# A decoder's self attentions: a recurrence with three terms instead of a position and a speed, three score banks, and a copy that changes engine

## The chip, the cores and the metric

The kernel runs on one core of a Trainium2 chip. The metric is the device time of one execution in microseconds (us). Five engines work from queues of their own and wait for each other by semaphores: TensorE (PE in the rows; PEld is its weight load), VectorE (DVE), ScalarE (ACT), GpSimd (POOL) and SyncE (SP, which here only issues transfers).

## The reference, cut to what matters

Four decoder layers run on x (4 batches, 512 tokens, 256 features): each has a self attention, a cross attention and a feed-forward part, and each of the twelve parts ends in `x = layernorm(x + part(x))`. The change touches the first self attention, and the machinery that the self attentions of layers 0, 1 and 3 share (layer 2 has a state-space scan instead). The first one, with 16 heads of 16 features, is:

```python
attn = causal_attention(layernorm(x)) @ out_w + out_b
x = x + attn
ctx = attn
xs = layernorm(x); vs = 0
def step(carry, _):
    xs, vs = carry
    u = tanh(ctx @ w_ctx + xs @ w_x + b_inl)
    vn = vs + DT * (u - xs - vs)          # DT = 0.1
    xn_ = xs + DT * vn
    return (xn_, vn), None
(xs, vs), _ = scan(step, (xs, vs), length=8)
x = x + xs
x = x + ffn(layernorm(x))
```

Layer 1 has a causal self attention with low-rank projections. Layer 3 has 16 heads of local attention (the 128 keys before a token) and 4 heads over 64 pooled chunks of the sequence, which count as a fifth set of four heads.

## The kernel before

All twelve parts run one after the other; each is a chain of stages, and a stage ends for all engines together. Activations stay in SBUF. PSUM has eight banks of 512 float32 columns for 128 partitions.

**The recurrence** (`recurrence_stage`, lines 1593 to 1663). `state`, `speed`, `rest`, `drive` and `u` hold features by tokens in float32, 1024 columns for each batch; `drive` is the part of the tanh's argument that stays the same. A turn is one step for one batch, in the order step by step and batch by batch: 8 steps of 4 batches, 32 turns. TensorE multiplies the state by `w_x` (line 1617: four products of 512 columns, which the rows count as eight, since each product shows twice). For batches 0 and 2 it first puts `drive` into the bank, by two products with the identity (line 1611), and ScalarE takes the tanh straight from PSUM (line 1659). For batches 1 and 3 VectorE adds `drive` (line 1631, `add_drive`) and ScalarE takes the tanh from SBUF (line 1663). Then VectorE makes speed (1638 in step 0, 1641 after it), state (1643) and, but for the last step, rest (1647), which is what is left of the speed without the next tanh. Afterwards `turn_back` transposes the state tile by tile and line 1584 adds it to x.

**The self attentions** (`self_attention_stage`, from line 2448). A group g is four heads of one batch: 16 groups in layers 0 and 1, 20 in layer 3. For each group:

- *Score items* (line 2613, masks 2616): scores with queries on the partitions, from which VectorE takes each row's maximum (line 2783). A causal group has six items, a local one four, a pooled one one. After the last, VectorE splits the negated maxima into three bfloat16 parts (lines 2766 to 2774).
- *negative* (line 2641): TensorE turns the parts, ScalarE copies them out of PSUM to `below` (line 2733), and SP writes them by three transfers into three more rows of the queries' stack `qs` (line 2565). `shifted` products of the group wait for these transfers.
- *shifted* units (lines 2660 and 2663): scores with keys on the partitions, the maxima already taken off. ScalarE takes the exponential (line 2723) into `ring`. A causal group has eleven units, a local one seven, a pooled one four.
- *values* (line 2681): the exponentials by v, in four sums, one for each step over the keys; the first step of a causal group has four units. ScalarE copies the finished bank to `held` (line 2728). One group later TensorE turns it (*output*, line 2632) and VectorE divides (lines 2808 and 2816).

The banks are used so: items (scores, output, and *pieces*, the projections of a coming batch) take turns in two slots of two banks each (0 to 3), and an item waits until VectorE has taken the one two places ahead. Shifted units alternate between banks 4 and 5, so a unit waits for the exponential two units back. Values and *negative* of a group share bank 6 or 7, by the group's parity.

The order of the work is one list, `plan`, built before the program, and TensorE, ScalarE and VectorE each go through it. While group g is under way it contains the score items of g + 2, *negative* of g + 1 and *output* of g - 1. In the first group of a batch ScalarE also issues the loads of the next batch's stacks (line 2742), after a wait for the stores of its pieces (line 2748).

## Time and profile before

| | |
|---|---|
| median of 3 runs | 6405.16 us (6396.51 to 6411.74) |
| the profiled execution | 6408.89 us |
| its span in the trace | 6407.2 us |
| PE busy | 4999.6 us, 78% of the span |
| DVE busy | 4003.5 us, 62% |
| ACT busy | 3175.6 us, 50% |
| POOL busy | 2594.7 us, 40% |

The shares are means over the whole span, whose stages have different bounds. The change touches four stretches: the self attention stages at about 82 to 335 us, 1814 to 2058 us and 4877 to 5164 us, and the recurrence at 401 to 545 us. A row of the timeline is start, duration, engine, line, operation, what it writes and reads, how many are merged in it, and in brackets how long the engine sat idle before it and what ended that. The end of a TensorE product is modelled, so start times are the better measure there.

### The profile page before, as it was taken

How to read it: one execution, taken by the hardware profiler on the slowest of the kernel's cores; microseconds unless marked ns; L12 is line 12 of the kernel's file. 1: busy time of each engine (PE TensorE's matmuls, PEld its weight loads, DVE VectorE, ACT ScalarE, POOL GpSimd, SP SyncE). 2: the span in 40 equal slices, each digit the busy share in tenths (PEclk: the TensorE clock that was granted, in tenths of full speed). 3: DMA queues.
4: the chain of work that ended last, by engine and by line, in shares of the span. 5: the costliest groups of instructions: out<-in, count | busy, mean ns of one | idle time of the engine just before them, and what ended most of it. 6: DMA issues, size and time to landing. Idle time of an engine off the chain costs nothing. (4 is left out here: it accounts for less than half of the span.)

```text
span 6407.2 us, 88542 instructions
## 1 busy us (share of the span) xinstructions
PE 4999.6 (78%) x28920; PEld 2687.3 (42%) x28975; DVE 4003.5 (62%) x13674; ACT 3175.6 (50%) x4742; POOL 2594.7 (40%) x1354
## 2 busy tenths in 40 slices
PE   5888899999578667677677666669966758888887
PEld 3444533333234344444444444446643433333325
DVE  4565444444445599999999999822354456666651
ACT  2422022222134499899899888812212313555561
POOL 1001155545420488888889887720022021000000
PEclk8999999999779687777677677679977868999998
DMA  4400100000052211101001100030004413222200
GB/s 86 72 1 0 35 11 11 1 1 1 4 86 36 65 31 28 36 25 33 27 25 28 32 14 14 9 90 1 1 14 81 67 35 76 42 52 42 42 11 27
DMA packets 175866, 206.78 MB, mean 32 GB/s; under 512 B 49380, under 2 KB 156652, under 8 KB 172012
## 3 DMA queue, kind: packets, MB, share of 16 engines
q1 hardware_dynamic: 136548, 139.15, 9.5%
q10 hardware_dynamic: 38856, 61.95, 5.7%
q8 instruction: 231, 3.78, 0.3%
q14 instruction: 231, 1.89, 0.1%
HBM read 144.68 MB, written 55.49 MB: 31 GB/s over the span
## 5 line engine op out<-in xcount | busy, mean ns | idle before, releaser
L1283 DVE MAX8 l_candidates<-psum 128x8 f32<-128x95 f32 (+1 forms) x4352 | 897.4, 253 | 131.6 <-PE psum L1097 130.8
L1110 PE MATMUL psum<-ident,l_probs 128*128 128x128 f32 (+1 forms) x3328 | 660.5, 356 | 363.9 <-ACT l_probsT L1200 338.1
L1013 POOL TENSOR_TENSOR l_below<-l_exps,l_signs 128x1601 f32<-128x1601 f32 x256 | 801.2, 3130 | 302.9 <-ACT l_signs L1216 296.8
L1020 POOL TENSOR_TENSOR l_probs<-l_exps,l_kept_signs 128x1601 f32<-128x1601 f32 x256 | 801.9, 3133 | 1.9 <-ACT l_kept_signs L1223 1.9
L1110 PEld LDWEIGHTS psum<-ident,l_probs 128*128 128x128 f32 (+1 forms) x3328 | 509.3, 184 | 552.5 <-ACT l_probsT L1200 440.7
L4035 ACT ACTIVATE l_ring<-psum 128x512 f32<-128x512 f32 (+1 forms) x832 | 460.6, 597 | 364.5 <-PE psum L3975 363.2
L4109 DVE TENSOR_REDUCE l_maxima<-psum 128x2 f32<-128x800 f32 (+1 forms) x512 | 482.3, 987 | 139.7 <-PE psum L3938 136.1
L1973 POOL TENSOR_TENSOR l_sums<-l_sums,l_ring 128x1024 f32<-128x1024 f32 x192 | 451.0, 2349 | 286.3 <-ACT l_ring L2091 284.9
L1097 PE MATMUL psum<-l_ks,l_qs 96*128 96x512 bf16 (+1 forms) x1024 | 321.1, 455 | 265.1 <-ACT l_exps L1243 264.4
L2091 ACT ACTIVATE l_ring<-psum 128x1024 f32<-128x1024 f32 (+1 forms) x208 | 213.1, 1024 | 614.9 <-PE psum L2053 614.9
L1243 ACT ACTIVATE l_exps<-psum,l_negmax 128x1601 f32<-128x1601 f32 x256 | 408.7, 1596 | 146.0 <-DVE l_negmax L1275 144.6
L1292 DVE MAX8 l_next_best<-l_below 128x8 f32<-128x1608 f32 x256 | 467.8, 1827 | 9.8 <-POOL l_below L1013 9.4
L1200 ACT ACTIVATE l_probsT<-psum 128x1024 f32<-128x1024 f32 (+1 forms) x512 | 435.1, 850 | 6.9 <-PE psum L1110 6.9
L1216 ACT ACTIVATE l_signs<-l_exps,l_edge_exp 128x1601 bf16<-128x1601 f32 x256 | 418.9, 1636 | 8.3
L1223 ACT ACTIVATE l_kept_signs<-l_exps,l_bound 128x1601 bf16<-128x1601 f32 x256 | 414.9, 1621 | 1.4 <-POOL l_probs L1020 1.4
L2723 ACT ACTIVATE l_ring<-psum 128x512 f32<-128x512 f32 (+1 forms) x480 | 262.5, 567 | 265.6 <-PE psum L2663 235.0
L2153 DVE TENSOR_REDUCE l_maxima<-psum 128x2 f32<-128x802 f32 (+1 forms) x256 | 244.7, 987 | 227.8 <-PE psum L2019 226.0
L2783 DVE TENSOR_REDUCE l_maxima<-psum 128x4 f32<-128x1024 f32 (+4 forms) x260 | 268.2, 1056 | 162.6 <-PE psum L2616 158.8
L3938 PE MATMUL psum<-l_ks,l_qs 96*128 96x400 bf16 (+1 forms) x1024 | 285.7, 363 | 56.3 <-DVE l_whole L4098 22.8
L3975 PE MATMUL psum<-l_qs,l_ks 99*128 99x512 bf16 (+1 forms) x832 | 300.9, 402 | 31.9 <-DMA l_qs<-l_below 29.4
L1312 DVE MATCH_REPLACE8 l_candidates<-l_first,l_candidates 128x34 f32<-128x34 f32 (+4 forms) x1536 | 324.9, 212 | 0.3
L1097 PEld LDWEIGHTS psum<-l_ks,l_qs 96*128 96x128 bf16 x1024 | 98.7, 117 | 457.4 <-ACT l_exps L1243 225.0
(627 smaller groups left out, 9286.2 us busy)
## 6 DMA issues: line engine op xcount, KB each, us to landing
l_ks<-l_k_parts SPq DMA_DIRECT2D x384, 50.0 KB, 2.0
l_ks<-l_k_parts SPq DMA_DIRECT2D x96, 200.1 KB, 7.0
l_ks<-l_k_parts ACTq DMA_DIRECT2D x54, 256.0 KB, 8.6
l_ctx_rows<-ctx_dram SPq DMA_DIRECT2D x8, 1536.0 KB
l_k_parts<-l_parts SPq DMA_DIRECT2D x90, 128.0 KB
l_qs<-l_q_parts ACTq DMA_DIRECT2D x36, 256.0 KB, 14.3
l_v_kept<-l_v SPq DMA_DIRECT2D x4, 1872.0 KB, 6.3
l_k_parts<-l_parts SPq DMA_DIRECT2D x24, 300.0 KB, 3.1
```

The source lines that it names most:

```text
L1013: pool.tensor_tensor(best.below[:, 0:M], best.exps[:, n % EXPS], bufs.signs[:], ALU.mult).then_inc(below_ready, 1)
L1020: pool.tensor_tensor(best.probs[:, n % 2], best.exps[:, n % EXPS], bufs.kept_signs[:], ALU.mult).then_inc(probs_ready, 1)
L1097: last = t_.matmul(core.psum[:, chunk(c)], best.qs[0:ROWS, g % 2, q * P:(q + 1) * P], best.ks[0:ROWS, g % 2, chunk(c)], start=True, stop=True)
L1110: last = t_.transpose(core.psum[0:r, 4 * BANK + j * P:4 * BANK + (j + 1) * P], best.probs[:, n % 2, (kt + j) * P:(kt + j) * P + r], core.i ...
L1200: nc.scalar.activation(best.probsT[:, n % SLOTS, kt:kt + count], core.psum[:, 4 * BANK:4 * BANK + count * P].rearrange("p (k n) -> p k n", ...
L1216: nc.scalar.activation(bufs.signs[:], best.exps[:, n % EXPS], ACT.Sign, scale=-1.0 - 2.0 ** -20, bias=bufs.edge_exp[:, n % 2:n % 2 + 1], a ...
L1223: nc.scalar.activation(bufs.kept_signs[:], best.exps[:, n % EXPS], ACT.Sign, bias=bufs.bound[:, n % 2:n % 2 + 1], accum_out=best.wrong[:, ...
L1283: vec.max(bufs.candidates[:, n % 2, i * BEST:(i + 1) * BEST], core.psum[:, c:c + w]).then_inc(segment_step, 1)
L1292: vec.max(bufs.next_best[:], best.below[:]).then_inc(below_taken, 1)
L1973: pool.tensor_tensor(sums[0:r, g % 2], sums[0:r, g % 2], ring[0:r, e % RING], ALU.add).then_inc(summed, 1)
L4035: nc.scalar.activation(ring[0:r, e % RING], core.bank(4 + e % 3)[0:r], ACT.Exp, scale=SCALE).then_inc(exp_ready, 1)
L4109: last = vec.reduce_max(maxima[:, g % 2, q, h, half], bank[:, :, 0:widths[half]], AX.X)
```

## The change

The recurrence eliminates the speed. With h the step size, the two equations give x(s+1) = (2 - h - h²) x(s) - (1 - h) x(s-1) + h² u(s). Divided by the s-th power of root = sqrt(1 - h), the coefficient of the last but one state is one, so each new state takes two operations of VectorE: `carry`, which makes of_state times the state less the state before (the buffers `state` and `other` take turns), and an update that adds the tanh with its factor. The identity products are gone: VectorE adds `drive` in all turns, as `u = root**s * product + drive`, and the tanh always reads SBUF. The last state is multiplied by root**8 where it is added to x. One large buffer is gone.

In the self attentions *negative* becomes an item in the two slots, and VectorE copies it out, not ScalarE. Values of all groups use bank 7. Shifted units rotate over banks 4, 5 and 6, and wait for the exponential three units back.

```diff
-    under = lambda b: b % 2 == 0
+    root = (1.0 - step_size) ** 0.5
+    of_state = (2.0 - step_size - step_size * step_size) / root
+    held = lambda s: (state, other)[s % 2]
...
-                if under(b):
-                    if s:
-                        pe.wait_ge(tanh_ready, i - B + 1)
-                    for f in range(DT):
-                        nc.tensor.matmul(pair(b)[:, f], core.ident[:], drive[:, b, f], start=True, stop=False)
...
-                v.tensor_tensor(u[:, b], pair(b), drive[:, b], ALU.add).then_inc(driven, 1)
+                v.scalar_tensor_tensor(out=u[:, b], in0=pair(b), scalar=root ** s, in1=drive[:, b], op0=ALU.mult, op1=ALU.add).then_inc(driven, 1)
+            def carry(i):
+                s, b = turns[i]
+                if s == 0:
+                    v.tensor_scalar(held(1)[:, b], held(0)[:, b], of_state - root, None, ALU.mult).then_inc(carried, 1)
+                else:
+                    dve.wait_ge(state_ready, i - B + 1)
+                    v.scalar_tensor_tensor(out=held(s + 1)[:, b], in0=held(s)[:, b], scalar=of_state, in1=held(s + 1)[:, b],
+                                           op0=ALU.mult, op1=ALU.subtract).then_inc(carried, 1)
+            add_drive(0)
             for i, (s, b) in enumerate(turns):
-                if i + 1 < len(turns) and not under(turns[i + 1][1]):
+                carry(i)
+                if i + 1 < len(turns):
                     add_drive(i + 1)
                 dve.wait_ge(tanh_ready, i + 1)
...
+                v.scalar_tensor_tensor(out=held(s + 1)[:, b], in0=u[:, b], scalar=step_size * step_size / root ** (s + 1), in1=held(s + 1)[:, b],
                                        op0=ALU.mult, op1=ALU.add).then_inc(state_ready, 1)
...
-        if what in ("scores", "output", "piece"):
+        if what in ("scores", "negative", "output", "piece"):
             items.add(what, g, i)
...
                 def negative(g):
+                    n = items.at["negative", g, 0]
+                    if n >= 3:
+                        pe.wait_ge(item_taken, n - 2)
                     pe.wait_ge(parts_ready, g + 1)
-                    if g >= 2:
-                        pe.wait_ge(values_held, g - 1)
...
-                    if e >= 2:
-                        pe.wait_ge(exp_ready, e - 1)
-                    bank = core.bank(4 + e % 2)[0:r, 0:unit.heads * width]
+                    if e >= 3:
+                        pe.wait_ge(exp_ready, e - 2)
+                    bank = core.bank(4 + e % 3)[0:r, 0:unit.heads * width]
...
                     if s == 0:
-                        pe.wait_ge(negative_copied, g + 1)
+                        if g >= 1:
+                            pe.wait_ge(values_held, g)
...
-                    elif what == "negative":
-                        act.wait_ge(negative_turned, g + 1)
-                        if g >= 2:
-                            act.wait_ge(below_loaded[g % 2], 16 * PARTS * (g // 2))
-                        nc.scalar.copy(below[:, g % 2], core.bank(6 + g % 2)[0:4 * PARTS]).then_inc(negative_copied, 1)
...
+                def take_negative(g):
+                    n = items.at["negative", g, 0]
+                    dve.wait_ge(item_ready, n)
+                    if g >= 2:
+                        dve.wait_ge(below_loaded[g % 2], 16 * PARTS * (g // 2))
+                    vec.tensor_copy(below[:, g % 2], slot(n)[0:4 * PARTS, 0:BANK]).then_inc(item_taken, 1)
```

What this moves, at three places. VectorE in the recurrence, two turns of step 2 before (batches 0 and 1):

```order
325 L1631 TENSOR_TENSOR l_0_xT_all<-psum,l_0_drive 128x1024
326 L1641 TENSOR_TENSOR l_0_speed<-l_0_xT_all,l_0_rest 128x1024
327 L1643 SCALAR_TENSOR_TENSOR l_0_state<-l_0_speed,l_0_state 128x1024
328 L1647 SCALAR_TENSOR_TENSOR l_0_rest<-l_0_speed,l_0_state 128x1024
329 L1641 TENSOR_TENSOR l_0_speed<-l_0_xT_all,l_0_rest 128x1024
330 L1643 SCALAR_TENSOR_TENSOR l_0_state<-l_0_speed,l_0_state 128x1024
331 L1647 SCALAR_TENSOR_TENSOR l_0_rest<-l_0_speed,l_0_state 128x1024
```

and two turns of a step now, in the same place of the program:

```order
341 L1638 SCALAR_TENSOR_TENSOR l_0_state<-l_0_other,l_0_state 128x1024
342 L1629 SCALAR_TENSOR_TENSOR l_0_xT_all<-psum,l_0_drive 128x1024
343 L1648 SCALAR_TENSOR_TENSOR l_0_state<-l_0_xT_all,l_0_state 128x1024
344 L1638 SCALAR_TENSOR_TENSOR l_0_state<-l_0_other,l_0_state 128x1024
345 L1629 SCALAR_TENSOR_TENSOR l_0_xT_all<-psum,l_0_drive 128x1024
346 L1648 SCALAR_TENSOR_TENSOR l_0_state<-l_0_xT_all,l_0_state 128x1024
```

Seven operations for two turns became six, and none now reads the result of the one right ahead of it: carry, the next turn's add_drive, update.

TensorE in the recurrence, the end of the old rows and the start of the new ones (a new row is a whole step of four turns):

```order
-L1611 MATMUL psum<-l_0_drive,ident 128x512 x2
-L1617 MATMUL psum<-l_0_state,l_0_w_x 128x512 x8
+L1608 UNCONDITIONAL_BRANCH
+L1616 MATMUL psum<-l_0_state,l_0_w_x 128x512 x16
+L1616 MATMUL psum<-l_0_other,l_0_w_x 128x512 x16
```

Ten products for two turns became eight.

ScalarE in the first self attention, at the first group of batch 1, where the loads of the next batch begin. Before:

```order
142 L2728 COPY l_0_held<-psum 128x512
143 L2723 ACTIVATE l_0_ring<-psum 128x512
144 L2742 DMA l_0_ks<-l_0_k_parts 16x8192 x2
145 L2723 ACTIVATE l_0_ring<-psum 128x512
146 L2742 DMA l_0_ks<-l_0_k_parts 16x8192
147 L2723 ACTIVATE l_0_ring<-psum 128x512
148 L2742 DMA l_0_ks<-l_0_k_parts 16x8192
149 L2733 CAST l_0_below<-psum 12x512
150 L2723 ACTIVATE l_0_ring<-psum 128x512
```

and now:

```order
127 L2721 COPY l_0_held<-psum 128x512
128 L2716 ACTIVATE l_0_ring<-psum 128x512
129 L2730 DMA l_0_ks<-l_0_k_parts 16x8192 x2
130 L2716 ACTIVATE l_0_ring<-psum 128x512
131 L2730 DMA l_0_ks<-l_0_k_parts 16x8192
132 L2716 ACTIVATE l_0_ring<-psum 128x512
133 L2730 DMA l_0_ks<-l_0_k_parts 16x8192
134 L2716 ACTIVATE l_0_ring<-psum 128x512
```

VectorE in the same group now (the rows before lack only the CAST):

```order
180 L2762 TENSOR_TENSOR l_0_max_parts<-l_0_rest,l_0_max_parts 128x4x4
181 L2771 TENSOR_REDUCE l_0_maxima<-psum 128x2
182 L2781 CAST l_0_below<-psum 12x512
183 L2803 RECIPROCAL l_0_share<-psum 128x16
184 L2811 TENSOR_TENSOR l_0_o<-psum,l_0_share 128x4x64
```

The copy to `below` left ScalarE's queue, where it stood behind three exponentials and four loads, and stands on VectorE's, behind the reduction of one score item. TensorE's order in the self attentions is the same as before; only its waits and banks differ.

## Rows read from the trace of the kernel before

**Rows 1.** Stretches: start:end, length, busy of PE, PEld, DVE, ACT, POOL, clock.
```profile
401.07:544.70 143.63, 137.57 (x320) 60.68 (x320) 129.35 (x108) 34.57 (x33) 0.00 (x0) 0.99 0.00 0
82.00:345.00 263.00, 212.37 (x1567) 103.53 (x1585) 138.72 (x222) 118.48 (x224) 24.59 (x21) 0.91 0.43 73
291.29:302.53 11.24, 10.47 (x95) 5.37 (x95) 7.66 (x14) 6.69 (x14) 0.00 (x0) 1.00 0.05 1
```

**Rows 2.** Timeline of TensorE, first turns of the recurrence.
```profile
402.86 7.03 PE L1617 MATMUL psum<-l_state,l_w_x 128*128 128x512 f32 x16
409.73 1.88 PE L1611 MATMUL psum<-l_drive,ident 128*128 128x512 f32 x4
```

**Rows 3.** Timeline of VectorE, two turns of the recurrence.
```profile
427.09 1.23 DVE L1631 TENSOR_TENSOR l_xT_all<-psum,l_drive 128x1024 f32<-128x1024 f32 x1
428.23 1.22 DVE L1641 TENSOR_TENSOR l_speed<-l_xT_all,l_rest 128x1024 f32<-128x1024 f32 x1
429.48 1.23 DVE L1643 SCALAR_TENSOR_TENSOR l_state<-l_speed,l_state 128x1024 f32<-128x1024 f32 x1
...
434.39 1.23 DVE L1647 SCALAR_TENSOR_TENSOR l_rest<-l_speed,l_state 128x1024 f32<-128x1024 f32 x1
435.68 1.23 DVE L1631 TENSOR_TENSOR l_xT_all<-psum,l_drive 128x1024 f32<-128x1024 f32 x1
```

**Rows 4.** Timeline of the recurrence's last turns.
```profile
538.67 1.23 DVE L1631 TENSOR_TENSOR l_xT_all<-psum,l_drive 128x1024 f32<-128x1024 f32 x1 [2.57 <-PE psum L1617]
...
543.46 1.23 DVE L1643 SCALAR_TENSOR_TENSOR l_state<-l_speed,l_state 128x1024 f32<-128x1024 f32 x1
```

**Rows 5.** Timeline of one causal group, from its exponentials to its first values.
```profile
289.94 1.74 ACT L2723 ACTIVATE l_ring<-psum 128x512 f32<-128x512 f32 x3
...
291.58 0.56 ACT L2733 CAST l_below<-psum 12x512 bf16<-12x512 f32 x1
...
292.04 0.95 ACT L2723 ACTIVATE l_ring<-psum 128x512 f32<-128x512 f32 x2
...
292.68 1.07 PE L2681 MATMUL psum<-l_ring,l_v 128*32 128x512 f32 x8 [0.55 <-ACT l_ring L2723]
```

**Rows 6.** Line 4113, in the last cross attention (count, duration ns min/median/max).
```profile
L4113 DVE CAST l_below<-psum x16: 668/678/680, 5352.3 to 6202.3; 12x512 bf16<-12x512 f32 x16
```

**Rows 7.** Timeline of a batch's first group and the group after it.
```profile
171.54 0.39 PE L2641 MATMUL psum<-ident,l_max_parts 128*12 128x128 bf16 x4
...
172.80 0.78 ACTq L2742 DMA_DIRECT2D l_ks<-l_k_parts  x2
...
174.65 0.56 ACT L2733 CAST l_below<-psum 12x512 bf16<-12x512 f32 x1
...
175.24 1.81 SPq L2565 DMA_DIRECT2D l_qs<-l_below  x3
...
188.71 0.39 PE L2660 MATMUL psum<-l_qs,l_ks 99*128 99x512 bf16 x1 [3.38 <-DMA l_qs<-l_below]
```

**Rows 8.** Timeline of TensorE: other places where it waited for that transfer.
```profile
253.28 0.39 PE L2660 MATMUL psum<-l_qs,l_ks 99*128 99x512 bf16 x1 [3.32 <-DMA l_qs<-l_below]
...
1916.76 0.61 PE L2660 MATMUL psum<-l_qs,l_ks 99*128 99x512 bf16 x1 [3.95 <-DMA l_qs<-l_below]
...
1977.70 0.39 PE L2660 MATMUL psum<-l_qs,l_ks 99*128 99x512 bf16 x1 [1.78 <-DMA l_qs<-l_below]
...
5003.70 0.61 PE L2660 MATMUL psum<-l_qs,l_ks 99*128 99x256 bf16 x2 [7.98 <-DMA l_qs<-l_below]
```

**Rows 9.** The stretch right behind the first such wait, columns as in rows 1.
```profile
189.50:192.80 3.30, 3.30 (x17) 1.96 (x16) 1.23 (x1) 2.48 (x5) 0.00 (x0) 0.50 0.99 129
```

**Rows 10.** Timeline of layer 3's stage: a wait for `held`; a group with the pooled item.
```profile
4968.81 0.38 PE L2641 MATMUL psum<-ident,l_max_parts 128*12 128x128 bf16 x4 [1.56 <-ACT l_held L2728]
...
5096.55 0.58 ACT L2733 CAST l_below<-psum 12x512 bf16<-12x512 f32 x1 [0.44 <-PE psum L2641]
...
5096.75 0.17 DVE L2774 TENSOR_TENSOR l_max_parts<-l_rest,l_max_parts 128x16 bf16<-128x16 f32 x1
```

More of the change, by code:

```diff
@@ L1616, in _ @@
                     for k in range(DT):
-                        last = nc.tensor.matmul(pair(b)[:, f], w_x[:, k, f * P:(f + 1) * P], state[:, b, k],
-                                                start=(k == 0 and not under(b)), stop=(k == DT - 1))
+                        last = nc.tensor.matmul(pair(b)[:, f], w_x[:, k, f * P:(f + 1) * P], held(s)[:, b, k], start=(k == 0), stop=(k == DT - 1))
                 last.then_inc(products_ready, 1)
@@ L1653, in _ @@
             for i, (s, b) in enumerate(turns):
[L1654 to L1663 removed]
+                act.wait_ge(driven, i + 1)
+                nc.scalar.activation(u[:, b], u[:, b], ACT.Tanh).then_inc(tanh_ready, 1)
+    return root ** steps
 def quad_plan(quads, kts):
@@ L2822, in _ @@
                         take_scores(g, i)
+                    elif what == "negative":
+                        take_negative(g)
                     elif what == "piece":
```

57 lines of the change are left out of this document (19 added, 38 removed).

## The prediction

> **What bounds the kernel now.** I read first how busy the engines are by stretch, then who waits at the places that the change touches [rows 1]. In the recurrence TensorE is busy for 137.57 of 143.63 us and VectorE for 129.35: both nearly full, ScalarE not. In the first self attention's stage TensorE has 212.37 of 263 us, and in a quiet causal group 10.47 of 11.24 us, VectorE 7.66 and ScalarE 6.69. TensorE sets the pace there too, less what it waits for ScalarE and for small transfers.
>
> Which of two full engines holds the recurrence is seen from start times, not from busy time. Eight products (16 in the row) take from 402.86 to 409.73 us, 0.859 each, in step 0, where VectorE holds nothing up [rows 2]. Two turns have ten of them: 8.59 us. Two turns of VectorE last from 427.09 to 435.68, 8.59 us too [rows 3]. But the gaps between starts differ: 1.14 us where an operation doesn't need the one ahead (427.09 to 428.23), 1.25 where it does (428.23 to 429.48), and 1.29 ahead of the add that waits for the products. Without that wait the last gap would be 1.14 and the pair 8.44. So TensorE sets the pace, and VectorE would follow 2% behind.
>
> **The recurrence.** TensorE loses two of ten products: 32 turns by 4 is 128, not 160. 32 x 0.859 = 27.5 us, if nothing else becomes the bound. VectorE has three operations a turn, where it had seven for two turns: carry, the next turn's add_drive, update. None reads the one right ahead of it, so I take the gap of 1.14: 3.42 us a turn, against 4 x 0.859 = 3.44 for TensorE. That is a draw, and TensorE still has it by a hair. The multiply-add with PSUM that takes the place of the plain add isn't in this trace as such; the plain add from PSUM and the multiply-adds from SBUF both show 1.22 to 1.23, so I give it the same. Step 0's carry reads one tensor only and is bounded above by that.
>
> Latencies don't join the loop: the products of a turn wait for the update of four turns before. That update follows the tanh of its turn by one add_drive, and two turns of products (6.9 us) still lie ahead on TensorE when it is done at about 2.4 us. ScalarE is busy 34.57 us for 32 tanhs and a table load, not over 1.1 each [rows 1]: it has 3.44 for one, and the add_drive that it needs ended about 2.3 us before the update wants the tanh.
>
> The end: before, from the last add at 538.67 to the end of the last state at 543.46 + 1.23 = 544.69, 6.0 us [rows 4]. Now: from the last add's start, the update of turn 30 after 1.14, the carry of turn 31 after 2.28, and the last update, which needs that carry, 1.25 later, for 1.23: 4.8 us, with the tanh beneath. That gives 1.2 more. Sum: 28.7 us. If VectorE's gap is 1.25 throughout, a turn is 3.75, which gives back 32 x 0.31 = 10: 18.7. These are the ends, 18 to 29. I take 28.7, since the row with 1.14 shows just the case of no dependence.
>
> Here a rule speaks against the change. Trainium skill, VectorE: DVE Perf Modes, section The DRAIN you can't avoid: the next operation does not start until the pipe is empty, and a semaphore costs nothing extra. By it the gap would not depend on who needs whom, so it would be the 1.25 us of a dependent pair, VectorE would be the bound, and the gain would be the 18.7. The trace does not agree: 1.14 stands beside 1.25.
>
> The 16 adds of the state to x become multiply-adds of 256 columns; by the bounds above they cost the same, and I count 0.
>
> **The self attentions, a causal group.** From 289.94 to the values at 292.68 ScalarE has no gap: three exponentials, `below` at 291.58, the fourth exponential at 292.04, and the values wait 0.55 us for it [rows 5]. Three banks let TensorE run further ahead, but the values still need the fourth exponential. So what counts is that `below` leaves this chain: its gap on ScalarE is 292.04 - 291.58 = 0.46 us, and I take 0.4. Behind the values the group is TensorE's work, so it keeps this gain. 15 of 16 groups in layers 0 and 1 (the first of each stage runs into a transfer wait that isn't shortened): 30 x 0.4 = 12. Ends: 5 (where a piece takes ScalarE's place in the queue, TensorE is nearer to being the bound) and 17 (all of TensorE's 0.55 at this place).
>
> VectorE takes the copy over, 0.68 us [rows 6]. It is busy 7.66 of 11.24 and becomes 8.34; the copy stands between a reduction and a reciprocal ahead of which VectorE is idle. Cover lost, it would cost 0.68 x 52 groups = 35 us. The new wait, values of a group for `held` of the one before, is free: on ScalarE `held` stands ahead of the very exponentials that these values need. Queued behind VectorE's wait for *negative* is the division of *output*, which TensorE issues later anyway.
>
> **Transfers that come late.** In a batch's first group *negative* is turned at 171.54, but ScalarE is stuck behind the wait for the pieces' stores until 172.80, then issues loads of 256 KB, and copies `below` only at 174.65. SP issues its three small transfers at 175.24, behind five loads, and the next group gets them at 188.71, after a wait of 3.38 us [rows 7]. VectorE would have copied by about 172.6, so SP issues at the same time as the first load and some 2.5 us earlier. The wait should go, there and at 3.32, 3.95 and 1.78 us [rows 8]: together 12.4; I take 11. Layer 3's 7.98 us [rows 8] I leave whole: there the group's first values stand ahead of *negative* in TensorE's order, and they wait for an exponential behind the same loads.
>
> This draws on the order in which transfers are served. Trainium skill, DMA: Bandwidth & Descriptors, section Queues, rings and completion order: each DMA engine round-robins between the queue rows it has work for, packet by packet. By that rule SP's small transfers would not line up behind ScalarE's loads, and landing would move by the 2.5 us of the issue and no further: some 9.3 us for the four, 2 less than I take. The trace speaks for a line: issued at 175.24, awaited until 188.71.
>
> Behind such a wait the clock stands at 0.50, for 3.3 us with TensorE full behind the first [rows 9]: half of that, 1.6, is lost. Four such come to 6.6, which I take as the upper end, and 4 as the value, since ScalarE paces part of it and the wait for the stores stays.
>
> **Layer 3.** The exponentials ahead of a local group's first values are two, and `below` stands behind them; I take half of a causal group's gain: 16 x 0.2 = 3. *Negative* no longer waits for `held`, which cost 1.56 us at one place in each of two batches [rows 10]; TensorE needs the same exponentials soon after, so I take 2, not 3. Against that, where the group holds the pooled item, the copy now stands behind VectorE's whole split of the maxima: it ended at 5096.55 + 0.58 = 5097.13 and would end at 5096.75 + 0.17 + 0.7 = 5097.6, and the wait of the next group grows by that [rows 10]. At two places that costs about 1. Sum 4, ends 0 and 10.
>
> **Sum.** 28.7 + 12 + 11 + 4 + 4 = 59.7 us. The profiled execution took 6408.89 us, 1.7 more than its span and 3.7 (0.06%) above the median of 6405.16. I apply the sum to the median: 6345.5, say 6346.
>
> **The rivals.**
> 1. *VectorE becomes the recurrence's bound.* One gap of 1.25 in all cases, or 0.02 us more on the multiply-add. For: the draw of 3.42 against 3.44 leaves no room. Against: the gap of 1.14 [rows 3]. It gives 49.7 us instead of 59.7: 6355. Chance 0.2.
> 2. *The attentions give little.* The place of the fourth exponential is taken by the next wait (TensorE is full to 93%), the loads still precede the small transfers, and the clock stays low. For: in groups with pieces TensorE hardly waits for `below`. Against: the 3.1 us between *negative* and its copy [rows 7]. It gives 28.7 + 3: 6373. Chance 0.15.
> 3. *Slower.* TensorE, at 100% through the recurrence, now pauses at each turn, and the granted clock falls to 0.50 as it does behind waits [rows 9]. All products at half clock would be 128 x 1.72 = 220 us instead of 137.4: 82 slower, 6487 with nothing else, 6456 with the attentions' 31. It decides from where more than 28.7 + 31 = 59.7 us are lost, which is 54% of the recurrence's products. Against: the quiet group held 1.00 at 10.47 of 11.24, with pauses of half a microsecond. Chance 0.03.
> 4. *No change*: the recurrence falls to 18.7 and VectorE's 35 us come onto the path in place of the gains. It gives about 6400. Chance 0.04.
>
> **How the numbers follow.** Forecast 0.58, rivals 0.2, 0.15, 0.03, 0.04. All terms at their good ends (29 + 17 + 12.4 + 6.6 + 10) give 75: 6330. Rival 2 with VectorE as the bound too gives 22: 6383; I end at 6380. A measurement of this kernel tells 0.2% (13 us) from no change. Faster by more: 0.92 (the forecast, rivals 1 and 2, less 0.01 for an end of rival 2 near zero), within: 0.05, slower: 0.03.
>
> **What the profile would show.** The recurrence from first product to last update near 115 us, products back to back, three VectorE starts per 3.44 us. If VectorE is the bound: 125, TensorE pausing at each turn. A quiet causal group at 10.8 us, not 11.24; DVE CAST of about 0.68 us, 52 of them; the waits of 3.38, 3.32, 3.95 and 1.78 us gone, those of layer 3 still near 7; a clock of 1.00 in the place of the 0.50 behind the waits. I am wrong if the groups keep 11.2 us, if the small transfers land as late as before, or if the clock falls within the recurrence.

## The result and the profile after

The kernel before took 6408.09 us (median of four runs, 6396.51 to 6411.74), the changed one 6363.60 us (four runs, 6356.57 to 6370.84), 44.5 us less. The ratio is 0.9926, 95% interval 0.9905 to 0.9946: faster by some 0.7%, inside the forecast's range of 6330 to 6380 and 18 us above its 6346. Rival 2's 6373, with attentions that give little, lies 9 us away on the other side. The ratios, here and below, are estimated from executions of both kernels in one set of runs and can differ a little from the quotient of two medians, which is 0.9931 here. The profiled executions took 6408.89 and 6370.84 us, spans 6407.2 and 6369.2, so the two traces differ by 38.0 us.

The table follows the offset between the two traces at the same instruction of TensorE. A positive number is time lost.

| stretch | after against before, us |
|---|---|
| up to the recurrence's first product, first self attention included | +1.2 |
| recurrence, first product to the next stage's first (144.15 to 115.50 us) | -28.7 |
| unchanged stages up to the second self attention | -10.4 |
| second self attention | +0.8 |
| latent products behind it, unchanged | -9.9 |
| unchanged, up to the third self attention | +1.2 |
| third self attention | -1.8 |
| unchanged, to the end | +9.5 |

The recurrence gave what was forecast. The attentions, which should have given 31 us, gave next to nothing in these two traces, and steps of 10 us stand in stages that the diff doesn't touch.

The stretches of the changed kernel, columns as in [rows 1]: the recurrence, the first attention's stage, and a quiet causal group, that is, one without pieces of a coming batch and without a late transfer.

```profile
402.31:517.27 114.96, 110.10 (x256) 48.52 (x256) 108.12 (x96) 35.09 (x33) 0.00 (x0) 1.00 0.00 0
82.00:345.00 263.00, 211.36 (x1567) 104.64 (x1585) 148.32 (x238) 111.26 (x208) 24.59 (x21) 0.89 0.44 73
280.48:291.39 10.91, 10.12 (x95) 5.48 (x95) 8.24 (x15) 6.20 (x13) 0.00 (x0) 1.00 0.28 97
```

The recurrence is 143.63 - 114.96 = 28.67 us shorter than in [rows 1]. A quiet group is 10.91, not 11.24. Over the whole attention stage hardly anything has moved: TensorE is busy for 211.36 us against 212.37, at a clock of 0.89 against 0.91.

Timeline of the changed kernel's recurrence, against [rows 2 to 4]: start, length, engine, line.

```profile
402.31 13.97 PE L1616 MATMUL psum<-l_state,l_w_x 128*128 128x512 f32 x32 [1.22 <-PEq L47]
...
455.22 1.22 DVE L1648 SCALAR_TENSOR_TENSOR l_state<-l_xT_all,l_state 128x1024 f32<-128x1024 f32 x1
...
456.36 1.22 DVE L1638 SCALAR_TENSOR_TENSOR l_state<-l_other,l_state 128x1024 f32<-128x1024 f32 x1
...
457.52 1.23 DVE L1629 SCALAR_TENSOR_TENSOR l_xT_all<-psum,l_drive 128x1024 f32<-128x1024 f32 x1
...
458.66 1.22 DVE L1648 SCALAR_TENSOR_TENSOR l_state<-l_xT_all,l_state 128x1024 f32<-128x1024 f32 x1
...
512.45 1.23 DVE L1629 SCALAR_TENSOR_TENSOR l_xT_all<-psum,l_drive 128x1024 f32<-128x1024 f32 x1
...
516.04 1.23 DVE L1648 SCALAR_TENSOR_TENSOR l_state<-l_xT_all,l_state 128x1024 f32<-128x1024 f32 x1
```

Four turns of products take 13.97 us with no gap, and VectorE starts every 1.14 to 1.16 us, 3.44 us a turn. The multiply-add that reads PSUM takes 1.23 us, as the add did. The granted clock stayed at 1.00 throughout. From the last add to the end are 4.8 us, where there were 6.0.

Timeline of a quiet causal group, the counterpart of [rows 5].

```profile
280.05 1.58 ACT L2716 ACTIVATE l_ring<-psum 128x512 f32<-128x512 f32 x3
...
281.01 0.38 PE L2633 MATMUL psum<-ident,l_max_parts 128*12 128x128 bf16 x4
...
281.81 0.98 ACT L2716 ACTIVATE l_ring<-psum 128x512 f32<-128x512 f32 x2 [0.18 <-PE psum L2655]
282.09 0.67 DVE L2781 CAST l_below<-psum 12x512 bf16<-12x512 f32 x1
...
282.46 1.07 PE L2674 MATMUL psum<-l_ring,l_v 128*32 128x512 f32 x8 [0.46 <-ACT l_ring L2716]
```

`below` has left ScalarE. The fourth exponential now waits 0.18 us for its scores, which stand behind the turning of the negative maxima (281.01) on TensorE, and the values still wait 0.46 us.

Timeline from the first group of a batch on, the counterpart of [rows 7], with two later groups' waits.

```profile
174.25 1.81 SPq L2557 DMA_DIRECT2D l_qs<-l_below  x3
...
175.30 0.95 ACTq L2730 DMA_DIRECT2D l_ks<-l_k_parts  x2
...
186.60 0.31 ACTq L2730 DMA_DIRECT2D l_qs<-l_q_parts  x1
...
191.07 1.81 SPq L2557 DMA_DIRECT2D l_qs<-l_below  x3
...
204.02 0.39 PE L2652 MATMUL psum<-l_qs,l_ks 99*128 99x512 bf16 x1 [2.57 <-DMA l_qs<-l_below]
...
267.06 0.60 PE L2652 MATMUL psum<-l_qs,l_ks 99*128 99x512 bf16 x1 [4.22 <-DMA l_qs<-l_below]
```

The small transfer of 174.25 is issued ahead of all twelve loads, and its wait (3.38 us in [rows 7]) is gone, as forecast. The next one is issued at 191.07, behind the last load (186.60) and while the loads still move, and now its group waits: 2.57 us, and 4.22 a batch later. In the second attention 3.95 and 1.78 of [rows 8] have become 3.20 and 4.87, each one group on. In all, the waits have not shrunk: the view of waits gives, from 82 to 345 us, 11.1 us in four before and 12.1 in five after. Over the three attentions they are 49.9 us before and 56.7 after.

Why they are late is seen in the stretches from the first loads to the landing of the small transfer (the last two columns: share of the DMA engines, GB/s).

```profile
177.00:201.00 24.00, 21.95 (x166) 10.92 (x168) 14.45 (x22) 11.56 (x22) 1.77 (x2) 0.90 1.02 121
201.00:202.20 1.20, 0.43 (x8) 0.16 (x8) 0.87 (x5) 0.00 (x0) 0.00 (x0) 1.00 0.65 54
```

All DMA engines are full until 201.00, twelve loads of 256 KB in some 25 us. The first packet of the small transfer moves at 201.49, 10.4 us behind its issue, and TensorE goes on at 204.02. The trace before shows the same order: issued at 175.24 behind five loads, the small transfer moved from 184.67 to 185.9, as the fifth load landed (185.52) and with seven loads still to come. The backlog had not become smaller; it only caught the next group.

### The profile page after: what moved, and what is told of

It is laid out like the page before. It is cut to its first block and busy times, and to the rows that moved or that the text cites. A ratio compares the mean times of both kernels' runs of the same rounds, so it can differ in the third digit from the quotient of the medians.

```text
span 6369.2 us, 88402 instructions
## 1 busy us (share of the span) xinstructions
PE 4951.2 (78%) x28856; PEld 2672.0 (42%) x28911; DVE 4013.2 (63%) x13714; ACT 3152.1 (49%) x4690; POOL 2594.5 (41%) x1354
## 5 line engine op out<-in xcount | busy, mean ns | idle before, releaser
L2085 ACT ACTIVATE l_ring<-psum 128x1024 f32<-128x1024 f32 (+1 forms) x208 | 213.1, 1024 | 611.4 <-PE psum L2047 611.4
```

## The experiments

**The two halves.** One kernel has the new recurrence alone, the other the attentions' part alone:

```diff
-            recurrence_stage(core, w_x, drive, state, speed, rest, xT, STEP, STEPS)
+            factor = recurrence_stage(core, w_x, drive, state, other, xT, STEP, STEPS)
```

> The kernel before with the new recurrence and nothing else (second-order equation, three VectorE operations a turn); the attentions stay as they were. Theory (backlog): the recurrence carries nearly the whole result. In the two traces its stage ends 26.9 us earlier against its start, so this run should stand 25 to 29 us under the kernel before, ratio 0.9955 to 0.9961. Rival (the split that was forecast, 28.7 from the recurrence and 31 from the attentions, with 18 us lost somewhere else in the changed kernel): also 28.7 here; the two part only in the next run. A result under 20 us would mean that a part of what the traces show at the recurrence's end is a matter of chance between executions.

Measured: 6384.93 us, ratio 0.9958 (0.9944 to 0.9971), 26.4 us under the kernel before in the same set of runs. The stage's length is that of the changed kernel to 0.1 us.

> The changed kernel with the recurrence as it was: only the attentions' part of the change. Theory (backlog): the quiet causal groups give 0.33 us each, some 30 times, about 10 us, but the groups with pieces, whose score slots now also carry the negative maxima, give 0.2 to 0.3 us each back, and the waits for the small transfers only move on to the next group; sum 1 to 5 us faster than before, ratio 0.9992 to 0.9998 (at most 15 us, with the 10 us by which the two profiled executions differ outside the changed stages). Rival (the forecast's sum): 12 + 11 + 4 + 4 = 31 us, ratio 0.995.

Measured: 6402.89 us, ratio 0.9993 (0.9983 to 1.0003), 8.4 us under the kernel before and not to be told from it. The interval reaches down to 0.9983, 11 us, so the forecast's 31 us are out. The two halves don't sum to the whole: 35 us by their medians where the whole gave 44.5, and by the ratios 31 us where it gave 47, there and when it was run again (below). The missing 15 us are at the edge of what the intervals leave open, and no run shows what they are made of.

**The same code again.** Nothing is edited here.

> The changed kernel once more, unaltered, as a measure of how far two profiled executions of the same code differ. In the trace of the changed kernel the three attentions and the recurrence's end stand, against the kernel before, at +2.08 (the first value bank copied in the first attention), -0.01 (the last), -27.41 (the recurrence's end), -37.79 (the second attention's start), -37.01 (its end), -46.95 (latent products behind it) and -47.53 us (the third attention's end). The recurrence should again give 26.5 to 27.5 us between its start and its end. If the three steps of 5 to 10 us outside the changed stages belong to the code, they return; if they are the clock's chance, they come at other places or not at all, and the first attention may end up to 7 us earlier or later. Time: within 5 us of 0.9926 times the kernel before.

Measured: ratio 0.9927 (0.9914 to 0.9941), 6372.07 us where the kernel before had 6423.15. The second attention starts 37.7 us ahead of the kernel before, as in the first trace (37.8), the third ends 47.3 us ahead (47.5). But the latent products behind the second attention, from its last turned value bank to the ninth group of products, took 84.7 us and not 80.1. So not every step is the code's.

**The lengths of the attentions.** One sum serves for the rest: the three stretches from the first turned value bank of a self attention to its last one (in the third attention the last but one). It was 632.0 us before and 632.8 with the new recurrence alone; with the attentions' change it was 628.7, 627.3 (again), 622.0 (attentions alone), 621.0 (the run with another order in the recurrence, below) and 625.5 (half of its products, below). That is 632.4 against 624.9 on the mean. The gain of some 8 us is no larger than the spread between executions of the same attention code.

**A bank of its own for the negative maxima**, with two banks of shifted scores as before. In the first kernel VectorE copies it, in the second ScalarE (two of the edits):

```diff
-                        last = t_.matmul(slot(n)[0:4 * PARTS, q * P:(q + 1) * P], max_parts[:, g % 2, q], core.ident16[:], start=True, stop=True)
+                        last = t_.matmul(core.bank(6)[0:4 * PARTS, q * P:(q + 1) * P], max_parts[:, g % 2, q], core.ident16[:], start=True, stop=True)
...
-                    bank = core.bank(4 + e % 3)[0:r, 0:unit.heads * width]
+                    bank = core.bank(4 + e % 2)[0:r, 0:unit.heads * width]
```

> The changed kernel, but the negative maxima are turned in a bank of their own (6) instead of in a score slot, still copied by VectorE; so the shifted scores have two banks again, as before, and the values keep one. Theory (slots): the piece groups lose the 0.2 to 0.3 us that the slots cost them (some 27 of them with pieces in layers 0 and 1 and 16 in layer 3: up to 10 us), the quiet groups lose what the third bank gave; the price of the third bank is open between 0 and 0.33 us a group, so this run stands between 10 us under and 5 us over the changed kernel, 6354 to 6369. Rival (the third bank carries the causal gain and the slots cost nothing): 10 us slower than the changed kernel, some 6373.

> The changed kernel with the negative maxima in a bank of their own and copied by ScalarE as before (two banks of shifted scores, one of values): it differs from the run with the own bank and VectorE's copy (6373.87) by the engine of the copy alone. Theory (the engine matters little, since ScalarE's copy of 0.71 us stands where the groups with pieces wait for VectorE anyway): within 5 us of that run, 6369 to 6379. Rival (ScalarE paces the quiet causal groups, so its copy comes back at 0.33 to 0.4 us in each of some 30 groups): 10 to 12 us more, 6384 to 6386, about where the kernel before with the new recurrence stands (6384.93). On the clock: in the six traces so far TensorE's clock falls from 1.00 to 0.50 in the latent products after the second attention some 14 us later with three banks (three traces) than with two (three traces), which is worth 10.5 us; if that follows the banks, this run has the early fall, if it is chance, it may have either.

Measured: 6373.87 us (ratio 0.9941, 0.9928 to 0.9955) and 6385.59 us (0.9944, 0.9929 to 0.9959). Against the kernel before, which in the second set of runs was slower too, the two are the same, and 0.0015 and 0.0018 above the changed kernel, within the intervals. 6373.87 is the first rival's number and outside the theory's 6354 to 6369, but the sums of the attentions, 632.0 and 631.0, are only 2 to 11 us above those of the changed kernel's attentions, too little against their spread of 8 to give the third bank a price. What the parts are worth in a quiet group shows in the starts of the copies of the value bank, first with VectorE's copy, then with ScalarE's:

```profile
286.76 0.58 ACT L2720 COPY l_held<-psum 128x512 f32<-128x512 f32 x1 [0.66 <-PE psum L2673]
297.75 0.58 ACT L2720 COPY l_held<-psum 128x512 f32<-128x512 f32 x1 [0.66 <-PE psum L2673]
```

```profile
291.01 0.58 ACT L2720 COPY l_held<-psum 128x512 f32<-128x512 f32 x1 [0.66 <-PE psum L2673]
302.24 0.58 ACT L2720 COPY l_held<-psum 128x512 f32<-128x512 f32 x1 [0.66 <-PE psum L2673]
```

10.99 and 11.23 us, against 10.91 with three banks. Of the 0.33 us, 0.24 come from the copy's engine and 0.08 from the third bank. The second rival's price for a group, 0.33 to 0.4, was above the measured 0.24, and its count of 30 was far off: only four groups in each of the first two attentions have this period at all.

**The loads of two batches made small.**

```diff
                         to, of = moves[g][i]
+                        if g >= 2:
+                            to, of = to[:, 0:1], of[:, 0:1]
```

> The changed kernel, but the loads of keys and queries of the third and fourth batch in each attention bring one of sixteen heads (16 KB in place of 256 KB); the rest of these batches is left out, so the output is another. The loads of the second batch are whole and serve as the comparison within the run. Theory (a group's small transfer is late because it stands behind the large loads issued ahead of it): the waits of the second batch stay (1.58 and 0.87 us at 126.75 and 141.14 of the changed kernel), and those of the later batches (2.57 and 4.22 in layer 0, 3.20 and 4.87 in layer 1, 7.57, 0.63, 7.79 and 2.99 in the third attention, 33.8 in sum) fall to under 0.5 each; those of the last group (2.86 three times, 2.11) stay, since no load is under way there; the time falls by 20 to 34 us, to 6330 to 6344. Rival (the small transfer is late by the time at which it is issued, or by its own fixed time): these waits stay within 1 us of what they are and the time within 5 us of 6363.6. Second rival (the waits go, but others take their place): waits under 0.5 and the time down by less than 10 us. The clock in the latent products falls late, as in the three traces with three banks.

Measured: 6546.89 us, ratio 1.0191 (1.0173 to 1.0209), which neither side expected. The time of the whole can't be read here. The sparse attention's stage repairs rows whose largest entries its quick search missed, in a branch that depends on the data, and other data made it run. The view of line 1429 in this kernel:

```profile
L1429 DVE MAX8 l_first<-l_probs x14: 1828/1828/1829, 4191.3 to 4286.4; 128x8 f32<-128x1601 f32 x14
L1429 DVE MAX8 l_first<-l_below x2: 1829/1829/1829, 4187.3 to 4259.7; 128x8 f32<-128x1601 f32 x2
```

The changed kernel has nothing on that line. Stages that don't hold this branch can still be compared one by one. All waits of TensorE for small transfers in the first attention are these:

```profile
126.66 0.39 PE L2652 MATMUL psum<-l_qs,l_ks 99*128 99x512 bf16 x1 [1.66 <-DMA l_qs<-l_below]
...
140.85 0.39 PE L2652 MATMUL psum<-l_qs,l_ks 99*128 99x512 bf16 x1 [0.67 <-DMA l_qs<-l_below]
...
314.37 0.39 PE L2652 MATMUL psum<-l_qs,l_ks 99*128 99x512 bf16 x1 [2.87 <-DMA l_qs<-l_below]
```

The whole loads keep their waits (1.66 and 0.67, expected 1.58 and 0.87), the small ones have none, and the last group's, with no load under way, stays. It is the same in the other two attentions. The three attentions' sum is 584.2 us, 37 to 44.5 less than in the five traces with the whole loads and more than the 34 us of waits: TensorE's clock behind the waits and ScalarE's time for issuing may have part in the other 3 to 10, which no run separates. The backlog of loads is the cause of the late transfers.

**Two other placings of the loads.** First six in each of the first two groups, spread (the first edit alone); then the same, one behind each of the first exponentials (both edits):

```diff
-        coming = [("load", g // QUADS + 1, r) for r in range(len(moves[1]))] if p == 0 and b + 1 < B else []
+        shares = [6, 6] if QUADS == 4 else [7, 7, 4]
+        coming = [("load", b + 1, r) for r in range(sum(shares[:p]), sum(shares[:p + 1]))] if p < len(shares) and b + 1 < B else []
...
-            upto = -(-len(coming) // (len(units) - i))
+            upto = max(1, -(-len(coming) // (len(units) - i)))
```

> The changed kernel, with the twelve loads of the coming batch's keys and queries issued in the first two groups of a batch, six in each (7, 7 and 4 of eighteen in the third attention), instead of all in the first. Theory (backlog: the small transfer of a group waits behind all that was issued ahead of it, some 2.1 us for each load of 256 KB): the backlog halves, and the waits of 2.3 to 4.9 us in layers 0 and 1 (ten or so) and of 5 to 8 us in layer 3 (three) shrink to under 1 us each; about 25 us less waiting, of which the TensorE then gives some back at other waits: 10 to 25 us faster than the changed kernel, 6340 to 6353. Rival (a small transfer shares the queues packet by packet and is late for another reason, its own fixed time): no change, within 3 us of 6363.

> The changed kernel, with the loads shared between the first two groups of a batch (six each; 7, 7 and 4 in the third attention) and issued one behind each of a group's first exponentials, so that a group's six loads (6 x 2.1 = 12.6 us) are over before the group is (14 to 16 us). Theory (a small transfer stands in line behind the loads issued ahead of it): no small transfer of the next group is then late, and the loads themselves are there when the third group asks; of the waits of 33.8 us in groups 5 to 15 of the three attentions some 5 remain, and as with the small loads the attentions end some 30 us earlier: ratio to the kernel before 0.988, some 6335. Rival (with both groups loading, each has one transfer that is just late, as in the spread of before, whose waits were 25 us): waits over 15 us and the time within 5 us of the changed kernel, ratio 0.993.

Measured: 6362.44 us, ratio 0.9931 (0.9917 to 0.9945), and 6368.23 us, ratio 0.9922 (0.9908 to 0.9935). Both are the changed kernel's time, against the theory's 10 to 30 us. Waits of the second in the third attention:

```profile
4912.04 0.61 PE L2653 MATMUL psum<-l_qs,l_ks 99*128 99x256 bf16 x2 [5.57 <-DMA l_qs<-l_below]
...
4983.44 0.61 PE L2653 MATMUL psum<-l_qs,l_ks 99*128 99x256 bf16 x2 [5.59 <-DMA l_qs<-l_below]
...
5055.10 0.60 PE L2653 MATMUL psum<-l_qs,l_ks 99*128 99x256 bf16 x2 [8.89 <-DMA l_qs<-l_below]
```

In each batch the loads now make two transfers late, these and a smaller one ahead of each (1.16, 0.93 and 4.47 us). Sums of the attentions: 626.0 and 635.7. The rival holds: in all three placings tried, the same bytes lie in front of some small transfer.

**Order and banks on top of it.** Both kernels keep the second placing of the loads. The first also moves each *negative* one block of shifted scores back, by the edit below; the second instead takes the bank of its own with VectorE's copy, as above.

```diff
     plan += [("output", G - 1, 0)]
+    for j in range(len(plan) - 2, 0, -1):
+        if plan[j][0] == "negative" and plan[j + 1][0] == "shifted":
+            plan[j], plan[j + 1] = plan[j + 1], plan[j]
```

> The kernel with the loads early in two groups, and in the order of the work each turning of the negative maxima stands one block of shifted scores later, so that these shifted scores no longer wait on TensorE for the maxima's parts. Theory (in a quiet causal group the fourth exponential waits 0.18 us for shifted scores that stand behind the negative): each of some 30 quiet groups gets 0.1 to 0.2 us shorter, 3 to 5 us in all; the groups' period falls from 10.91 to 10.75 us. Rival (the maxima's copy is then later, and with it the next group's small transfer, or the wait is passed on to the values, which waited 0.46 us in the same place): the period stays at 10.9 and the time within 2 us of the run before this one. The period in the trace decides.

Measured: 6384.86 us, ratio 0.9945 (0.993 to 0.9959), 16.6 us above the run without the change of order (6368.23). Starts of the copy of the value bank:

```profile
289.99 0.58 ACT L2725 COPY l_held<-psum 128x512 f32<-128x512 f32 x1 [0.66 <-PE psum L2678]
300.62 0.58 ACT L2725 COPY l_held<-psum 128x512 f32<-128x512 f32 x1 [0.66 <-PE psum L2678]
```

10.63 us, 0.28 less than 10.91 and more than the theory's 0.2: the wait of 0.18 was real and bought back. Yet the attentions' sum is 640.0, the worst so far (236 us in the third attention, against 231 without the change of order). The negative maxima, and with them the small transfers, now come later where transfers are late already, which would explain it, but 4.3 us more is within the spread. They are 4.3 of the 16.6; 9.7 between the two traces lie in the unchanged stages ahead of the second attention.

> The kernel with the loads early in two groups, but with the negative maxima in a bank of their own and two banks of shifted scores (as in the run with the own bank, copied by VectorE): what the third bank is worth where no small transfer is late. Theory (the third bank gives a quiet group 0.33 us and the slots take 0.2 to 0.3 back in a group with pieces): within 3 us of the run with the loads early in two groups, on either side. Rival (the banks' gain of some 10 us was only hidden by the late transfers): 8 to 12 us slower than that run. The length of the attentions in the trace, from the first to the last copy of a value bank, decides.

Measured: 6391.52 us, ratio 0.9957 (0.9943 to 0.9971). That is 23 us above the run with the loads early (6368.23), but the attentions' sum, 640.2 to 635.7, holds 4.5 of it. Between the two traces another 9.7 lie in the unchanged stages ahead of the second attention (1238.1 and 1228.4 us from the recurrence's end) and 7.5 in those behind the third. The 4.5 us are over the theory's 3 and under the rival's 8 to 12, and smaller than the spread of the same attention code, so the run doesn't decide between them. What it does show is that the time of the whole can move by five times what the changed stages do.

**What paces the recurrence.** In the first kernel the update stands right behind the carry that it reads:

```diff
             for i, (s, b) in enumerate(turns):
-                carry(i)
                 if i + 1 < len(turns):
                     add_drive(i + 1)
+                carry(i)
```

> The changed kernel, with one order changed: in each turn of the recurrence VectorE adds the drive of the next turn first, then carries, and the update follows right behind the carry whose output it reads. Theory: VectorE paces the recurrence by starts 1.14 us apart where an operation doesn't need the one right ahead of it (1.14 to 1.16 in the changed kernel's trace) and 1.25 where it does (the pair speed, update of [rows 3]): the turn grows from 3.43 to 3.53 us, 32 turns, so the recurrence's stage is 3 us longer, unless TensorE, which is back to back at 3.44, hid a part; 6366 to 6367 in all. Rival (TensorE alone paces it, and VectorE's starts only follow): the stage stays within 0.5 us. The stage's length in the trace decides, not the medians. The clock in the latent products falls late.

Measured: 6379.1 us, ratio 0.9935 (0.9921 to 0.9949); the stage is 121.1 us against 115.5. Its turn in the timeline:

```profile
454.08 1.22 DVE L1638 SCALAR_TENSOR_TENSOR l_state<-l_other,l_state 128x1024 f32<-128x1024 f32 x1
455.39 1.23 DVE L1648 SCALAR_TENSOR_TENSOR l_state<-l_xT_all,l_state 128x1024 f32<-128x1024 f32 x1
456.54 1.22 DVE L1629 SCALAR_TENSOR_TENSOR l_xT_all<-psum,l_drive 128x1024 f32<-128x1024 f32 x1
457.67 1.22 DVE L1638 SCALAR_TENSOR_TENSOR l_state<-l_other,l_state 128x1024 f32<-128x1024 f32 x1
```

1.31 from the carry to the update that needs it, 1.15 and 1.13 otherwise: 3.59 a turn. TensorE no longer sets the pace, and the stage is 5.6 us longer, where 3 were expected from 1.25.

In the second kernel half of the products is left out:

```diff
-                    for k in range(DT):
-                        last = nc.tensor.matmul(pair(b)[:, f], w_x[:, k, f * P:(f + 1) * P], held(s)[:, b, k], start=(k == 0), stop=(k == DT - 1))
+                    for k in range(1):
+                        last = nc.tensor.matmul(pair(b)[:, f], w_x[:, k, f * P:(f + 1) * P], held(s)[:, b, k], start=True, stop=True)
```

> The changed kernel with half of the recurrence's products left out (the state's first half only), so the output is another. TensorE then has 1.72 us of work a turn in place of 3.44. Theory (both engines stand within 0.02 us of each other a turn, VectorE at three starts of 1.14): the turn stays at 3.42 to 3.45 and the stage within 1 us. Rival (TensorE is the bound and VectorE's gap of 1.14 is only its waiting for TensorE): the turn falls towards VectorE's own time, three operations of 1.08 to 1.10 us back to back, 3.3 us or less, and the stage is at least 4 us shorter. Third way: TensorE now has gaps, its granted clock falls below 0.8, and the stage grows through the products' time only if these pass the turn (2 x 1.72 = 3.44, so at most to 3.5 a turn). The clock in the latent products of the second layer falls late.

Measured: 6506.47 us, ratio 1.0133 (1.0117 to 1.0148), again with the repair's branch in it. The turn:

```profile
449.93 1.21 DVE L1629 SCALAR_TENSOR_TENSOR l_xT_all<-psum,l_drive 128x1024 f32<-128x1024 f32 x1
451.06 1.21 DVE L1648 SCALAR_TENSOR_TENSOR l_state<-l_xT_all,l_state 128x1024 f32<-128x1024 f32 x1
452.20 1.22 DVE L1638 SCALAR_TENSOR_TENSOR l_other<-l_state,l_other 128x1024 f32<-128x1024 f32 x1
453.33 1.21 DVE L1629 SCALAR_TENSOR_TENSOR l_xT_all<-psum,l_drive 128x1024 f32<-128x1024 f32 x1
```

3.40 us with half of TensorE's work, against 3.44: VectorE by itself needs only 0.04 less than TensorE. The stage is 5.9 us shorter, not under 1: the first product is there 1.7 us sooner, and in step 0, whose carry takes 0.69 us, VectorE runs ahead. The turn is just under the theory's 3.42 to 3.45 and well above the rival's 3.3, so it bears the theory out; its bound for the stage was wrong.

## Why the prediction was right, and where it was wrong

**The recurrence** (28.7): measured 28.67, with each part: products 27.5, the end 6.0 to 4.8, the multiply-adds at the price of the adds. The choice of 1.14 over 1.25 as VectorE's gap decided between 28.7 and 18.7, and the run with the update behind the carry shows what the other order costs. Rival 1 missed by only 0.04 us a turn. Rival 3 feared that pauses of TensorE would bring its clock down. With half the products it paused 1.42 us at a turn, was busy for 17.24 of 30 us, and the granted clock stayed at 1.00 in that stretch. The Trainium skill, VectorE: DVE Perf Modes, section The DRAIN you can't avoid, says that the next operation does not start until the pipe is empty, and adds that one which is not held starts earlier. The prediction drew on the first half alone. By these starts the gap depends on the need, 1.14 us without it and 1.31 with it, though every operation tells a semaphore.

**The causal groups** (12): the step "15 of 16 groups in layers 0 and 1, 30 x 0.4" failed. The size was nearly right, 0.33, of which the copy's engine gives 0.24 where the prediction gave it 0.4. Its count was not: some eight groups are quiet, which makes 2.6 us. In the others pieces and late transfers set the period, and they moved either way: by the starts of the value bank's copy, the groups of 16.52 us in the first attention became 16.84, and one of 13.23 in the second became 12.63.

**Late transfers** (11): the step "the wait should go, there and at 3.32, 3.95 and 1.78" failed. At those places the waits went, by the mechanism named. But 25 us of loads are issued in one group, and the next small transfer was then the one behind them: the four waits of 12.4 us became 2.57, 4.22, 3.20 and 4.87, together 14.9. So one of the signs that the prediction named for its being wrong, small transfers that land as late as before, is there. This is rival 2's course, in the attentions, though its reason "the loads still precede the small transfers" holds for the next group's and not for the same one's. Here too the row was read for one group only. By the Trainium skill, DMA: Bandwidth & Descriptors, section Queues, rings and completion order, the small transfers would take turns with the loads, packet by packet. The traces do not agree: issued at 191.07 and awaited until 204.02, and never late with small loads, they stood in line.

**The clock** (4): the credit was given at the waits that moved, and the first attention's clock went from 0.91 to 0.89. **Layer 3** (4): 1.8 measured between the two traces, inside 0 to 10; no run shows which of its parts gave it.

**Rival 4**: its 6400 doesn't follow from its terms. 18.7 us gained and 35 lost make 6421, and with the 31 us of the attentions set against the 35 it is 6390.

**Beyond the forecast**: 28.7 us of the recurrence and some 8 of the attentions would bring 6408.09 to 6371, about rival 2's number. The median is 8 us better, about what the interval leaves open, and the steps outside the changed stages are of this size. That the time came out between the forecast and rival 2, and not beside rival 2, is luck as far as the prediction goes: of its 31 us for the attentions at most some 8 are seen. The latent products behind the second attention are one such step. Stretches of 10 us there, before and then after the change:

```profile
2130.00:2140.00 10.00, 9.23 (x15) 3.40 (x14) 0.00 (x0) 1.45 (x4) 0.00 (x0) 0.50 0.27 62
2140.00:2150.00 10.00, 9.23 (x14) 3.58 (x14) 0.00 (x0) 1.33 (x3) 0.00 (x0) 0.50 0.09 21
```

```profile
2092.00:2102.00 10.00, 8.47 (x26) 3.62 (x24) 0.00 (x0) 2.67 (x6) 0.00 (x0) 1.00 0.27 57
2102.00:2112.00 10.00, 9.27 (x22) 4.09 (x20) 0.00 (x0) 2.01 (x6) 0.00 (x0) 0.57 0.13 27
```

The same products run at 1.2 GHz before and for some 10 us longer at 2.4 GHz after. The stretch took 89.9 to 90.0 us in all five traces with two banks of shifted scores, and from 80.0 to 90.0 in the nine with three: five at 80.0 to 83.1, two at 84.7, one at 88.3 and one at 90.0. The expectation of the run with ScalarE's copy, that two banks go with the early fall of the clock, held there, but three banks don't always bring the late one. The same code gave 80.1 and 84.7. The clock of this unchanged stage thus goes with the kernel ahead of it, by up to 10 us; that the attention's timing shifts it is likely, but no run shows it, nor by what. It was in no term of the forecast, nor was the step of 10.4 us ahead of the second attention. That stretch, from the recurrence's end to the second attention's first product, took 1239.0 us before, 1228.6 after and 1230.5 with the same code again, and 1228.4 to 1239.0 in all fourteen traces. In its last 10 us the clock was 0.50 before and 1.00 in both traces of the changed kernel, so here too the gain goes with the clock. It isn't the recurrence's: with the new recurrence alone the stretch took 1238.9, with the attentions' change alone 1230.4.

## What to carry to other kernels

When a wait for a small transfer behind large ones goes away, look for the next small transfer: here the wait moved on by a group in all placings of the loads, and only fewer bytes took it away. By the same reasoning a slack longer than the whole backlog should do it too, which wasn't tried. Between two engines that are level, the order of the operations on the following one decides: keep an independent operation between writer and reader. And count the places that have a pattern before multiplying by them; a quiet group is one period in the trace, not a rule for the stage. Last, a total inside the forecast's range does not confirm its terms: measure the changed stages by themselves, since the unchanged ones moved by as much.

## What the chip showed beyond that

- VectorE's starts with 1024 f32 columns: 1.13 to 1.16 us apart without a dependence, 1.25 [rows 3] and 1.31 with one, the latter in the run with the update behind the carry.
- Taking data away can lengthen a kernel whose later stage branches on data: two kernels with less work took 85 and 126 us more than the kernel before, and the stages between the second and the third attention, where the repair branch ran, took 138 and 215 us more than before.
- A small transfer of one queue stood behind 256 KB loads of another: its first packet moved 10.4 us after its issue, and with the loads cut to 16 KB its wait was gone.
- TensorE's clock fell and rose at other places in two executions of the same code, worth 4.6 us in one stage.
